# Vision tower: the prologue in another order, large patch rows of group 0 moved within SBUF, x transposes ahead of the last fine tiles

## What was changed

Group 0's rows of the large patches go from `tok_sb` straight to `h_in` by four small DMAs; the other rows of group 0 are loaded in six pieces from DRAM, by SyncE and no longer by ScalarE, after the fine and mid stores and no longer after the large one. Both halves of the mid stores are cut in two, and SyncE takes one half. The v weights are loaded ahead of these loads, the ffn and output weights later. ScalarE casts the q and k weights ahead of the large store. On TensorE the transposes of group 0 stand ahead of the last three fine tiles and the position keys, and the bias bands between two of the q and k products. GpSimd splits the ffn weights after group 1 is normalized. The statistics of group 1 are taken between the two bands. In the first slot of group 1 two steps are joined, and the sum with `b_o` comes in slot 3. On the host the large patches' columns are ordered by image.

```diff
-FIRST_WRITES, FINE_WRITES, COARSE_WRITES = G // 2, (B - G) // 2, 2 * 4 + 2
+FIRST_WRITES, FINE_WRITES, COARSE_WRITES = G // 2, (B - G) // 2, 4 * 4
 REST = TOK_TILES.index(("fine", G // 2))
-FIRST_ROWS = len(TOK_TILES) - 3
-KEYS_AT = len(TOK_TILES) - 3
 FIRST_MID, LARGE = TOK_TILES.index(("mid", 0)), TOK_TILES.index(("large", 0))
+FIRST_ROWS, LATE_TILES = LARGE + 7, len(TOK_TILES) - 3
+FIRST_LOADS = [(max(a, t0), min(b, t0 + rows)) for t0, rows in TILES
+               for a, b in [(i * T, i * T + FIRST_TOKEN[2]) for i in range(G)] if max(a, t0) < min(b, t0 + rows)]
+FIRST_MOVES = [(i * T + FIRST_TOKEN[2], (i + 1) * T) for i in range(G)]
+EXTRA_LOADS = len(FIRST_LOADS) + len(FIRST_MOVES) - len(TILES)
 
...
+BANDS_AT = ("qk", 6)
...
+        def rows_landed(q):
+
+            return (q // 2 + 1) * 16 * len(TILES) + (1 - q % 2) * 16 * EXTRA_LOADS
+
+        def store_mid(eng, i, Y):
+
+            t = TOK_TILES[i][1]
+            rows = h_dram[:, FIRST_TOKEN[1]:FIRST_TOKEN[2], :].rearrange(
+                "b (Y y X x) d -> y x Y X b d", Y=2, X=2, y=2)[t // 2, t % 2, Y]
+            for X in range(2):
+                eng.dma_start(rows[X], tok_sb[2 * Y + X::4, i, :]).then_inc(coarse_wr, 16)
+
...
+            load_weights("v", WV, WIN)
+            for i in range(FIRST_MID, LARGE):
+                sp.wait_ge(tok_add, i + 1)
+                store_mid(sp, i, 1)
+            sp.wait_ge(first_wr, FIRST_WRITES * 16)
+            sp.wait_ge(coarse_wr, COARSE_WRITES * 16)
+            sp.wait_ge(cls_wr, 16)
+            sp.wait_ge(cleared, 1)
+            for a, b in FIRST_LOADS:
+                j, row = divmod(a, TILE)
+                sp.dma_start(h_in[row:row + b - a, 0, j, :], h_rows[a:b, :]).then_inc(h_ld[0], 16)
+            sp.wait_ge(tok_add, LARGE + 1)
+            for img, (a, b) in enumerate(FIRST_MOVES):
+                j, row = divmod(a, TILE)
+                n = b - a
+                sp.dma_start(h_in[row:row + n, 0, j, :], tok_sb[img * n:img * n + n, LARGE, :]).then_inc(h_ld[0], 16)
             for i in range(REST, len(TOK_TILES)):
                 t = TOK_TILES[i][1]
                 sp.wait_ge(tok_add, i + 1)
                 rows = h_dram[2 * t:2 * t + 2, FIRST_TOKEN[0]:FIRST_TOKEN[1], :].rearrange("b n d -> n b d")
                 sp.dma_start(rows, tok_sb[:, i, :]).then_inc(fine_wr, 16)
-            sp.wait_ge(h_ld[0], 16 * len(TILES))
-            load_weights("v", WV, WIN)
+            sp.wait_ge(fine_wr, FINE_WRITES * 16)
+            sp.wait_ge(large_wr, 16)
+            load_quad(1, 1)
             load_weights("in", WIN, WCOLS)
-            sp.wait_ge(fine_wr, FINE_WRITES * 16)
-            sp.wait_ge(coarse_wr, COARSE_WRITES * 16)
-            sp.wait_ge(cls_wr, 16)
-            sp.wait_ge(cleared, 1)
-            load_quad(1, 1)
             sp.dma_start(b_in[:, :], ins["b_in"]).then_inc(ld["bin"], 16)
-            sp.dma_start(w_o[:, :, :].rearrange("p c d -> p (c d)"), ins["w_o"]).then_inc(ld["o"], 16)
-            sp.dma_start(w_out[:, :, :].rearrange("p m d -> p (m d)"), ins["w_out"]).then_inc(ld["out"], 16)
             store_band(0, 0)
             store_band(0, 1)
             load_band(0, 0)
             load_band(0, 1)
+            sp.dma_start(w_o[:, :, :].rearrange("p c d -> p (c d)"), ins["w_o"]).then_inc(ld["o"], 16)
...
             split(1)
             work["norm1"](1, 1, 0)
+            pool.wait_ge(ln1_step, 18)
             split(2)
             pool.wait_ge(ld["const"], 32)
-            pool.wait_ge(ln1_step, 18)
             bias(0, 0, 0)
...
+            for i in range(LATE_TILES):
+                token_tile(i)
...
-            pe.wait_ge(p_done, 2)
-            bias_bands()
             pe.wait_ge(ld["const"], 32)
-            pe.wait_ge(tok_add, len(TOK_TILES))
+            pe.wait_ge(tok_add, LATE_TILES - 4)
             xt(0, 0, 0)
+            for i in range(LATE_TILES, len(TOK_TILES)):
+                token_tile(i)
+            windowed_keys()
             pe.wait_ge(w_split, 2)
+            pe.wait_ge(tok_add, LATE_TILES + 1)
             for kind, q, n in PROLOGUE:
+                if (kind, n) == BANDS_AT:
+                    pe.wait_ge(p_done, 2)
+                    bias_bands()
+                if (kind, n) == ("rel", 0):
+                    pe.wait_ge(tok_add, len(TOK_TILES))
                 work[kind](q, q, n)
             passes(iteration, tail)
 
@@ -1124,6 +1166,8 @@
...
+                if i == LARGE:
+                    round_weights(0)
                 act.wait_ge(tok_add, i + 1)
                 size = TOK_SIZE[kind]
                 rows = h_dram[:, FIRST_TOKEN[size]:FIRST_TOKEN[size] + GRIDS[size] ** 2, :]
@@ -1131,25 +1175,16 @@
                     act.dma_start(rows[2 * t:2 * t + 2].rearrange("b n d -> n b d"), tok_sb[:, i, :]).then_inc(
                         first_wr, 16)
                     continue
-                if kind == "mid":
-                    rows = rows.rearrange("b (Y y X x) d -> y x Y b X d", Y=2, X=2, y=2)[t // 2, t % 2]
-                else:
-                    rows = rows.rearrange("b (Y X) d -> Y b X d", Y=2)
-                for Y in range(2):
-                    act.dma_start(rows[Y], tok_sb[64 * Y:64 * Y + 64, i, :]).then_inc(coarse_wr, 16)
-
-            round_weights(0)
-            act.wait_ge(coarse_wr, COARSE_WRITES * 16)
-            act.wait_ge(first_wr, FIRST_WRITES * 16)
-            act.wait_ge(cls_wr, 16)
-            act.wait_ge(cleared, 1)
-            for j, (t0, rows) in enumerate(TILES):
-                act.dma_start(h_in[0:rows, 0, j, :], h_rows[t0:t0 + rows, :]).then_inc(h_ld[0], 16)
+                if kind == "large":
+                    act.dma_start(rows, tok_sb[:, i, :]).then_inc(large_wr, 16)
+                    continue
+                store_mid(act, i, 0)
+
+            xt(0, 0, 0)
...
-            for i in range(len(TOK_TILES)):
...
             norm1(0, 0, 1)
             xt(0, 0, 0)
-            dve.wait_ge(rel_bias_full, 1)
-            for half, ps in enumerate((pt_ps, s_ps[1])):
-                nc.vector.tensor_copy(rel_bias[0:T, half],
-                                      ps[0:T, 0:HH * RW].rearrange("p (h w) -> p h w", h=HH)).then_inc(
-                    rel_bias_done, 1)
+            for i in range(LATE_TILES, len(TOK_TILES)):
+                add_bias(i)
             for kind, q, n in PROLOGUE:
+                if (kind, n) == BANDS_AT:
+                    dve.wait_ge(rel_bias_full, 1)
+                    for half, ps in enumerate((pt_ps, s_ps[1])):
+                        nc.vector.tensor_copy(rel_bias[0:T, half],
+                                              ps[0:T, 0:HH * RW].rearrange("p (h w) -> p h w", h=HH)).then_inc(
+                            rel_bias_done, 1)
                 if kind == "xt":
-                    norm1(1, 1, 0)
                     norm1(1, 1, 1)
                 if kind != "v":
                     work[kind](q, q, n)
+                if (kind, n) == ("rel", 0):
+                    norm1(1, 1, 0)
             passes(iteration, tail)
 
 
@@ -1361,7 +1401,7 @@
```

More of the change, by code:

```diff
@@ L161 @@
 }
-FIRST_WO, FIRST_REST, FIRST_BIAS, LAST_WO = (7, 0), (7, 2), (0, 1), (7, 1)
+FIRST_WO, FIRST_REST, FIRST_BIAS, LAST_WO = (7, 0), (7, 2), (3, 0), (7, 1)
 FIRST_CHUNKS = 4
@@ L179, in planned @@
     plan = PLAN_FIRST if q == 0 else PLAN_LAST if q == NQ - 1 else PLAN
-    items = [("down" if kind == "held" else kind, q + QUAD_OF[kind], n) for kind, n in plan.get((slot, part), ())
+    entries = plan.get((slot, part), ())
+    if q == 1 and slot == 0:
+        entries = [entry for p in range(2) for entry in plan[0, p]] if part == 0 else []
+    items = [("down" if kind == "held" else kind, q + QUAD_OF[kind], n) for kind, n in entries
              if q + QUAD_OF[kind] < NQ and not (q == NQ - 2 and kind == "down" and n in HELD)
@@ L394, in build @@
         first_wr = sem("first_wr")
+        large_wr = sem("large_wr")
         cls_wr = sem("cls_wr")
@@ L604, in _ @@
                 if q == 0:
+                    sp.dma_start(w_out[:, :, :].rearrange("p m d -> p (m d)"), ins["w_out"]).then_inc(ld["out"], 16)
                     move_values(1, 1, (0,))
@@ L646, in bias @@
             def bias(q, par, _):
-                pool.wait_ge(h_ld[par], (q - par) * 24 + 48)
+                pool.wait_ge(h_ld[par], rows_landed(q))
                 if q > 1:
@@ L729, in _, with token_tile @@
             keep_streaming(2)
-            for i, (kind, t) in enumerate(TOK_TILES):
-                if i == KEYS_AT:
-                    windowed_keys()
+            def token_tile(i):
+                kind, t = TOK_TILES[i]
+                bank = tok_ps[i % len(tok_ps) if i < LATE_TILES else 3 + i - LATE_TILES]
                 if i == 2:
@@ L754, in _ @@
                     products = [(pix[:, s, c, :], w_tok2[:, s, c, :]) for s in range(SUB) for c in range(PC)]
-                wait(pe, tok_add, i - len(tok_ps) + 1)
```

(14 more changed lines are left out.)

## The computation

```python
h = tok(x, W0, b0, W1, b1, W2, b2)      # patches of 8, 16, 32 pixels: 64 + 16 + 4 rows of 192
h = concat([cls_tok, h])                # (32, 85, 192)
h = h + attn(layernorm(h))              # 8 heads, keys of 64, values of 96, relative positions
h = h + ffn(layernorm(h))               # 192 -> 768 -> 192, exact gelu
```

## Where the time went without the edit

| what | value |
|---|---|
| median of 3 runs (lowest, highest) | 410.03 us (408.8, 415.31) |
| profiled execution, its span | 410.87 us, 408.7 us |
| PE busy, share of the span | 389.1 us, 95% |
| DVE, ACT, POOL busy | 260.6, 176.9, 91.8 us |
| DMA rate in the first three slices of 10.2 us | 299, 386, 177 GB/s |

### Its profile

The page is one execution under the profiler, slowest core; times in us unless marked ns, Lnnn a source line. Parts: engine busy times, 40 slices in busy tenths (PEclk is TensorE's granted clock), DMA queues, the critical chain, the costliest instruction groups (busy, mean ns, idle before and its releaser), DMA issues.

```text
span 408.7 us, 15481 instructions
## 1 busy us (share of the span) xinstructions
PE 389.1 (95%) x6558; PEld 357.1 (87%) x6558; DVE 260.6 (64%) x678; ACT 176.9 (43%) x356; POOL 91.8 (22%) x125
## 2 busy tenths in 40 slices
PE   8998979989999999999999998999999998899897
PEld 5996969979989999999899998999989997798787
DVE  1135577996748674977569574767587666774521
ACT  0032636533663348234643365244833474337431
POOL 3023442240312022312222031202231222131200
PEclk9999989999999999999999999999999999999999
DMA  8966865552443153423343144314442234320000
GB/s 299 386 177 211 264 149 135 141 129 57 119 113 90 26 127 90 102 59 99 79 114 84 36 118 104 99 25 115 103 97 64 57 98 112 71 64 11 12 17 26
DMA packets 43700, 43.72 MB, mean 107 GB/s; under 512 B 27040, under 2 KB 35568, under 8 KB 43536
## 3 DMA queue, kind: packets, MB, share of 16 engines
q1 hardware_dynamic: 41312, 39.30, 36.9%
q10 hardware_dynamic: 2288, 3.41, 2.4%
q0 software_dynamic: 32, 0.02, 0.0%
HBM read 20.11 MB, written 14.27 MB: 84 GB/s over the span
## 4 chain that ended last, share of the span: by engine, by line
PE 70%; DVE 8%; issue 7%; ACT 1%; POOL 1%; POOLq 0%; DVEq 0%
PE work_ps L792 11%; PE work_ps L905 10%; PE work_ps L956 10%; PE work_ps L941 8%; PE work_ps L806 7%; PE ot_ps L890 6%; PE work_ps L818 6%; PE s_ps L859 5%; PE pt_ps L872 4%; DVE xn L1191 1%; PE work_ps L777 1%; DVE smax L1246 1%; DVE arena_r L1225 1%; PE work_ps L926 1%; DVE shifted L1248 1%
## 5 line engine op out<-in xcount | busy, mean ns | idle before, releaser
L676 POOL TENSOR_TENSOR arena_p<-arena_p,precip 85x340 f32<-85x340 f32 x64 | 48.0, 750 | 219.7 <-DVE precip L1259 219.7
L1257 DVE TENSOR_REDUCE psums<-arena_p 85x4 f32<-85x340 f32 x64 | 31.5, 491 | 43.1 <-ACT arena_p L1038 42.9
L1038 ACT ACTIVATE arena_p<-shifted 85x340 f32<-85x340 f32 x64 | 30.4, 485 | 57.5 <-DVE shifted L1248 57.4
L905 PE MATMUL work_ps<-w_o,arena_o 128*114 128x192 f32 (+1 forms) x284 | 50.7, 328 | 1.3 <-ACT arena_o L1056 1.3
L956 PE MATMUL work_ps<-w_out,hid 128*114 128x192 f32 (+1 forms) x288 | 51.2, 329 | 0.1
L1225 DVE TENSOR_TENSOR arena_r<-work_ps,rel_bias 85x464 f32<-85x464 f32 x64 | 37.7, 629 | 18.7 <-PE work_ps L818 18.7
L1047 ACT COPY arena_p<-pt_ps 85x340 f32<-85x340 f32 x64 | 27.9, 436 | 45.0 <-PE pt_ps L872 44.7
L956 PEld LDWEIGHTS work_ps<-w_out,hid 128*114 128x114 f32 (+1 forms) x288 | 45.9, 178 | 1.4 <-issue 1.1
L905 PEld LDWEIGHTS work_ps<-w_o,arena_o 128*114 128x114 f32 (+1 forms) x284 | 45.4, 178 | 1.8 <-issue 1.6
L890 PE MATMUL ot_ps<-arena_p,arena_v 85*32 85x85 f32 x1536 | 35.4, 238 | 2.3 <-issue 1.2
L890 PEld LDWEIGHTS ot_ps<-arena_p,arena_v 85*32 85x32 f32 x1536 | 28.9, 109 | 9.1 <-issue 5.5
(11 more groups left out here) (123 smaller groups left out, 751.4 us busy)
## 6 DMA issues: line engine op xcount, KB each, us to landing
r_scratch<-arena_r SPq DMA_DIRECT2D x64, 116.0 KB
arena_r<-r_scratch SPq DMA_DIRECT2D x32, 212.5 KB
arena_v<-v_tiles SPq DMA_DIRECT2D x16, 240.0 KB
arena_v<-v_tiles SPq DMA_DIRECT2D x16, 144.0 KB
r_scratch<-arena_r SPq DMA_DIRECT2D x32, 58.0 KB
out_h<-y_sb SPq DMA_DIRECT2D x16, 85.5 KB
h_scratch<-arena_p SPq DMA_DIRECT2D x14, 96.0 KB, 2.1
h_in<-h_scratch SPq DMA_DIRECT2D x14, 85.5 KB
```

Source lines behind the costliest of these rows:

```text
L676: nc.gpsimd.tensor_tensor(probn[:, buf], prob[:, buf], precip[:, buf].unsqueeze(2).to_broadcast([T, HH, T]), ALU.mult).then_inc(probn_done, 1)
L905: last = nc.tensor.matmul(bank[0:rows, 0:D], ot_sb[:, c, t0:t0 + rows], w_o[:, c, :], start=(c == 0), stop=(c == OC - 1))
```

## A guess before measuring

TensorE was taken to bound the kernel (389.1 us busy of 408.7), so only prologue holes count. Terms: -4.7 (split) + 4.4 (later end of q and k products) - 1 (less traffic) = -1.3 us, about 409.0 us, range 403.0 to 414.0.

## Timing with the edit

New time over old: 1.0198, so slower.

| | median us | lowest, highest | runs | ratio to before (95% interval) |
|---|---|---|---|---|
| before | 411.02 | 408.8, 415.31 | 4 | |
| after | 419.27 | 416.69, 426.73 | 4 | 1.0198 (1.0108 to 1.0288) |

The loss is clear of noise, though not clear of 2%. The profiled execution of after is its fastest, 416.69 us with a span of 414.6, against 408.7 before.

What follows compares the result with a forecast made beforehand.

Steps and rivals of the forecast that it cites:

- GpSimd's ffn split behind group 1's scaling gives 4.7 us: Second TensorE hole, prologue: split put behind the scaling saves about 3.0 us, and 1.7 us of low clock, 4.7 in all.
- The transposes start 1 us later, at 38.2: First TensorE hole: ten load issues behind the v weights, partly offset by dropped waits, start group 0's transposes 1 us later.
- Work moved behind the transposes costs 5 us, of which 1.6 come back: Three fine tiles, keys and bands, some 5 us, come behind group 0's transposes; only 1.6 us of TensorE idling is given back.
- The clock falls only in the unlikely case: TensorE's clock in the first hole: lost only if the ten issues wait for mid stores and transposes start near 41 us.
- Less traffic from the output weights gives 1 us: Less traffic from the output weights may give back a microsecond, entered in the sum as -1 us.
- The worse case: Ten issues wait for mid stores queued behind the v weights; transposes start near 41 us, idle TensorE loses its clock: 414 us.

## Review

### Why the prediction was wrong

**The main cause of the loss.** The change makes TensorE wait 9.8 us, from 31.2 to 41.0, for the normalized rows of group 0 (the first four images), puts work behind that wait that used to run in it, and lets the clock fall for the work that follows. The sum can be read where ScalarE casts group 1's transposed x. With one part of the change alone, GpSimd's split of the ffn weights behind group 1's scaling, that is at 52.6 us; with the whole change, at 63.0, 10.4 us later. Of these:

- 4.5 us: the cast of group 0 comes at 41.8 us, not 37.3, because its rows land late. That such a delay reaches the end is shown by the kernel with ten idle products right ahead of the transposes, which started 9.0 us later and ended 8.7 later.
- 3.9 us: with the clock held up by nine idle products, which give nothing that is used, the way from group 0's cast to group 1's takes 19.2 us, not 15.3. That is the price of putting three fine tiles, the position keys and the bias bands behind the transposes; 2.9 us of it lie between the transposes and the first q product (4.02 us, not 1.11), where the tiles and keys stand. Undoing the order of tiles and keys alone brought the kernel from 419.27 to 415.4 us.
- 2.0 us: without the idle products the same way takes 21.2 us, as the clock is granted at 0.50 until 46 us. This share is read from the traces; the kernel with the idle products took 417.96 us, which can't be told from 419.27.

The good part of the change takes 5.6 us off the span (408.7 to 403.1), the rest adds 11.5 (403.1 to 414.6), 10.4 of them before group 1's cast. The sum is +5.9.

**Point by point:**

- *GpSimd's ffn split behind group 1's scaling gives 4.7 us.* Right. Alone it brought the kernel from 411.11 to 405.79 us (ratio 0.9897, 0.9820 to 0.9974), and the scalings from 3.96 to 0.96 us, and the clock, 0.66 from 55 to 60 us before, stayed at 1.00. The Trainium skill's page "GPSIMD Engine Reference", section "Specifications", says that GpSimd shares its SBUF interfaces with VectorE, with contention for some kinds of VectorE instructions; the trace agrees, with 3.96 against 0.96 us.
- *The transposes start 1 us later, at 38.2.* This is the step that failed. They started at 40.98, 3.8 us later. The forecast added 3.3 us for seven more issues and 2 for the v weights, and set 4.3 of these 5.3 against the waits for ScalarE's casts and the large store that fell away, a credit for which no row was given. Nothing of that credit showed. The old loads began at 29.12, right behind the casts; the new ones, behind only the first fine and the mid stores, began at 31.23. Even with the v weights moved behind these loads, or with all mid stores on ScalarE, they began at 29.25 and 29.26, no sooner than before. The issues were sized right, ten in 4.6 us where 4.7 were forecast, but part of them is hidden: from the first issue to the statistics ten transfers took 6.1 us (31.23 to 37.37) and three had taken 4.5. So the 3.8 us are 2.1 of later start and 1.7 of longer transfer. With the tiles ahead, three transfers took 3.44 us where ten took 6.33.
- *Work moved behind the transposes costs 5 us, of which 1.6 come back.* That is 3.4 us, and 3.9 were measured at full clock. The net is near, but partly by luck: 1.16 of the 1.6 us that TensorE idled lay ahead of the transposes, where it now idles 9.8, so they can't have come back, and the moved work was cheaper than 5.
- *The clock falls only in the unlikely case.* Wrong. It fell in the changed kernel, and with the tiles ahead as well (0.50 from 40 to 45 us), though not with idle products in the hole, and cost 2.0 us in the changed kernel. The worse case had named transposes near 41 us and a lost clock, which is what happened, but priced it at 414 us: the span of 414.6 is near that, the median of 419.27 is not, and the case was held unlikely.
- *Less traffic from the output weights gives 1 us.* Wrong, and it had no row behind it. In the kernel with three loads and the tiles ahead the two late loads landed at 64.6 and 82.1 us, where TensorE paused 1.6 us (from 64.5) and 1.8 us (from 81.5). With them early again both pauses went, but a wait of 2.1 us behind the moves of v came, and the median fell by 0.7 us only.

**What stays open.** Why the mid stores end late isn't settled. With the v weights moved away, or all mid stores on ScalarE, the loads began at 29.25 and 29.26, but with the tiles put ahead as well, moving the v weights made no difference (30.24 against 30.32). In executions with the same order of transfers up to that point the loads began anywhere from 30.32 to 32.62 us. Nor do the spans explain the whole difference of the medians: that is 8.3 us, of the spans 5.9. And with the tiles ahead, three loads and early output weights the kernel still took 413.3 us, 7.5 above the one with the split alone. Their spans differ by 8.6 us: 1.7 at group 0's cast, 2.6 on to group 1's, where the clock is granted at 0.62 and 0.69 (35 to 45 us), 3.2 on to group 2's, with the wait for v and a clock of 0.88 and 0.78 (70 to 80 us), and 1.1 behind it. The parts of the change that lie there, the place of the bands and the joined steps in group 1's first slot, were not undone alone.

### What to carry to other kernels

Before work is moved behind a wait, find out what ends that wait, from the issue of the last transfer to its landing, and let the work stay in front if the data may come late: filler behind a wait fills nothing. Splitting one transfer into several costs issues, here ten in 4.6 us for three in 1.0, and the data came 2.9 us later behind the first of them. A wait that falls away is worth something only if nothing else ends as late: here two waits were dropped, and the loads began no sooner. When a change has several parts, measure each alone: here one line gave 5.3 us, and the rest took 12 to 13.5.

### What the hardware showed that was not expected

- The time for which the clock stays low differs, and can eat a gain. In the changed kernel it was back at 1.00 by 47 us; in the kernel with all mid stores on ScalarE, where TensorE started 1.7 us sooner, it stayed at 0.50 beyond 50 us although TensorE was busy 5.00 us of each 5. The Trainium skill's page "TensorE: Matmul & The Clock Gate", section "What's actually happening", gives the two levels, 1.2 and 2.4 GHz, and says that the number of products at the lower one varies from run to run. The record agrees as far as it goes: the two kernels took 21.2 and 24.7 us for the same work, and four executions of the second took 415.56 to 427.05 us with a mean granted clock of 0.983 to 0.960.
- Three VectorE scalings of 114x192 took 3.96 us beside two GpSimd subtractions of 128x768, and 0.96 us without them, while the subtractions took 1.84 and 1.81 us beside the scalings and 1.82 and 1.81 without them: only VectorE paid.
- TensorE paused 1.4 us in the middle of the score products of the changed kernel (at 70.3 us), with no releaser in the trace, while the DMA engines were at a share of 0.77, just after a late load of the output weights w_o (issued at 63.2, landed 5.8 us later); in the kernel before, where w_o landed by 48 us, the pause at these products was 0.4 us. That the load causes the pause is not shown.
